# A routed-expert block on one core: the sent-row buffer cleared whole during attention from ScalarE's queue, y stores issued by ScalarE, output stores behind all unit loads

### What does this kernel compute?

```python
x = x + tanh(g_xattn) * mlstm(layernorm(x), ctx, ctx)          # 8 heads of 32, causal, per sequence
z = layernorm(x)
logits = einsum('btd,ed->bte', z, gate_w)
_, idx = top_k(logits + lb_bias, 2)                            # 2 of 8 experts for each row
w = sigmoid(take_along_axis(logits, idx)); w = w / (sum(w) + 1e-6)
hidden = square(relu(einsum('nd,ehd->neh', z, w1)))            # 256 -> 256 in each expert
moe = sum over the 2 chosen of w * (hidden @ w2[e])
shared = square(relu(z @ cfc)) @ cproj                         # one more expert, for every row
x = x + tanh(g_ffn) * (moe + shared)
```

### What was edited?

- Clears: SP no longer clears behind each expert. ACT's queue clears all of `xs`: 36 transfers of 512 KB (4 KB for each partition), two after each of the heads 0 to 5 of batches 1 to 3, and one of 256 KB before them. POOL waits for all of them before the first send. `blank` is four times as wide.
- Unit table: SP reads 8 of 23 entries before the first unit load and the others one by one between later loads.
- y stores: ACT issues them, each after the `unit_high` of three units later. Output stores stand on SP behind all 23 unit loads.
- Gather buffers: 8 in place of 4.
- Shared expert: ACT does `square(0)` and `square_high(0)` right after `relu(0)`; PE does `down(0)` and `places(3)` before `up(2)`; DVE does `square_low(0)` before the last `choose`, and `row_low(3)` before `place(3)`.
- DVE: `weigh` is split into `pick` and `weigh` and goes into the unit loop (u = 3, 4), `returns` is split into `match_blocks` and `return_rows` (u = 6, 7).
- Some semaphores are merged, without a change in what waits for what.

```diff
-XB, YB, HB, GB = 4, 6, 4, 4
+XB, YB, HB, GB = 4, 6, 4, 8
-Y_LAG, ADD_LAG, OUT_LAG = 7, 15, 18
+ADD_LAG, EARLY = 15, 8
+CLEAR = 4 * P
...
-        blank = sb("blank", [P, D])
+        blank = sb("blank", [P, CLEAR // P * D])
...
-            sp.wait_ge(blank_ok, 1)
-            clear(slice(E * REGION, E * REGION + UNIT))
             turn_rows(0)
...
-            sp.wait_ge(ends_ok, 1)
-            for e in range(E):
-                clear(bass.ds(sp.value_load(row_end[0:1, e:e + 1], min_val=0, max_val=E * REGION), UNIT))
             sp.wait_ge(table_ok, 1)
-            row0 = [sp.value_load(row_tab[u:u + 1, 0:1], min_val=0, max_val=E * REGION) for u in range(NU)]
-            sp.wait_ge(cleared, 16 * (E + 1))
+            row0 = [first_row_of(u) for u in range(EARLY)]
             sp.wait_ge(sent, 16 * 2 * C * B)
-            for v in range(CHUNKS + OUT_LAG):
...
+            for u in range(NU):
+                if u >= XB:
+                    sp.wait_ge(u_up, u - XB + 1)
+                sp.dma_start_transpose(xu[:, u % XB].rearrange("p t k s -> p (t k) s"),
+                                       xs.bitcast(BF16)[bass.ds(row0[u], UNIT), :]).then_inc(l_unit[u % XB], 16)
+                if XB - 1 <= u < NU - EARLY + XB - 1:
+                    row0.append(first_row_of(u + EARLY - XB + 1))
+            for t in range(CHUNKS):
+                store(t)
...
+            gp.wait_ge(cleared, 16 * (E * REGION // CLEAR + 1))
             for b in range(B):
                 gp.wait_ge(slot_ok, b + 1)
...
             router(3)
+            down(0)
+            places(3)
             up(2)
-            places(3)
-            down(0)
             down(1)
...
+            def clear(i):
+                s.dma_start(xs[i * CLEAR:(i + 1) * CLEAR].rearrange("(p j) d -> p (j d)", p=P), blank[:]).then_inc(cleared, 16)
+
+            CLEARS = E * REGION // CLEAR // (HG * (B - 1))
...
+                    if b == 1 and j == 0:
+                        act.wait_ge(route_const, 1)
+                        s.dma_start(xs[E * REGION:].rearrange("(p j) d -> p (j d)", p=P), blank[:, 0:UNIT // P * D]).then_inc(cleared, 16)
                     head_exp(b, j)
+                    if b >= 1 and j < CLEARS:
+                        clear(HG * CLEARS * (b - 1) + 2 * j)
+                        clear(HG * CLEARS * (b - 1) + 2 * j + 1)
...
             relu(0)
+            square(0)
+            square_high(0)
             copy_x(3, (2, 3))
             first_root(1, 3, mvB_ok, B - 1)
-            square(0)
             normaliseB(3, 0)
             normaliseB(3, 1)
             row_high(3)
-            square_high(0)
...
                 if u < NU:
                     unit_high(u)
+                if u >= 3:
+                    store_y(u - 3)
                 if u >= 2:
                     unit_y(u - 2)
+            store_y(NU - 2)
             unit_y(NU - 1)
+            store_y(NU - 1)
...
+            square_low(0)
             read_logits(3)
             choose(3)
+            row_low(3)
             place(3)
-            v.tensor_copy(row_end[:], cum[0:1, B - 1, C - 1, :]).then_inc(ends_ok, 1)
-            row_low(3)
-            square_low(0)
+            square_low(1)
             tables()
-            square_low(1)
             square_low(2)
...
-            weigh()
             accumulate(3)
...
                 if u == 3:
-                    returns()
+                    pick()
+                if u == 4:
+                    weigh()
+                if u == 6:
+                    match_blocks()
+                if u == 7:
+                    return_rows()
```

More of the change, by code:

```diff
@@ L248, in gated_block @@
         ones_v_ok, zero_ok, sel_ok = sem("ones_v_ok"), sem("zero_ok"), sem("sel_ok")
-        k_hi_ok, q_hi_ok, q_lo_ok, neg1_ok, decay_wide_ok, gate_lo_ok, head_rows_ok = (
-            sem(n) for n in ("k_hi_ok", "q_hi_ok", "q_lo_ok", "neg1_ok", "decay_wide_ok", "gate_lo_ok", "head_rows_ok"))
+        k_hi_ok, q_hi_ok, q_lo_ok, neg1_ok, decay_wide_ok, gate_lo_ok = (
+            sem(n) for n in ("k_hi_ok", "q_hi_ok", "q_lo_ok", "neg1_ok", "decay_wide_ok", "gate_lo_ok"))
         k_lo_ok = [sem(f"k_lo_ok{b}") for b in range(B)]
         am_hi_ok, am_rest_ok, neg_m_ok = sem("am_hi_ok"), sem("am_rest_ok"), sem("neg_m_ok")
-        zero2_ok = sem("zero2_ok")
         l_pad = [sem(f"l_pad{h}") for h in range(HG)]
@@ L281, in gated_block @@
         y_ok = sem("y_ok")
-        blank_ok, ends_ok, cleared = sem("blank_ok"), sem("ends_ok"), sem("cleared")
-        diag_ok, blocks_psum, slot_y_ok = sem("diag_ok"), sem("blocks_psum"), sem("slot_y_ok")
+        cleared = sem("cleared")
+        blocks_psum, slot_y_ok = sem("blocks_psum"), sem("slot_y_ok")
         block = es.enter_context(nc.Block())
@@ L321, in pad_group @@
                     sp.dma_start(q_pad[r:r + DH, :, hg * 4 + h, :], qT2[r:r + DH, :, b, hg, :]).then_inc(l_pad[hg], 16)
-            sp.wait_ge(zero_ok, 1)
-            sp.wait_ge(zero2_ok, 1)
+            sp.wait_ge(zero_ok, 2)
             sp.wait_ge(q_hi_ok, KC)
@@ L370, in store, with first_row_of @@
                 sp.dma_start(out[t // C, t % C * P:(t % C + 1) * P], x_all[:, t // C, t % C]).then_inc(stored, 16)
-            sp.wait_ge(ends_ok, 1)
-            for e in range(E):
-                clear(bass.ds(sp.value_load(row_end[0:1, e:e + 1], min_val=0, max_val=E * REGION), UNIT))
+            def first_row_of(u):
+                return sp.value_load(row_tab[u:u + 1, 0:1], min_val=0, max_val=E * REGION)
             sp.wait_ge(table_ok, 1)
-            row0 = [sp.value_load(row_tab[u:u + 1, 0:1], min_val=0, max_val=E * REGION) for u in range(NU)]
-            sp.wait_ge(cleared, 16 * (E + 1))
+            row0 = [first_row_of(u) for u in range(EARLY)]
             sp.wait_ge(sent, 16 * 2 * C * B)
-            for v in range(CHUNKS + OUT_LAG):
[L380 to L388, removed]
+            for u in range(NU):
[7 more added lines that the diff above has]
+                store(t)
             sp.wait_ge(stored, 16 * CHUNKS)
@@ L535, in _ @@
             g.iota(unit_no_i[:], [[0, 1]], base=0, channel_multiplier=1)
-            g.memset(blank[:], 0.0).then_inc(blank_ok, 1)
+            g.memset(blank[:], 0.0)
             g.iota(unit_row_i[:], [[1, NU]], base=0, channel_multiplier=0)
@@ L776, in _ @@
             pe.wait_ge(decay_wide_ok, 1)
-            pe.wait_ge(head_rows_ok, 1)
+            pe.wait_ge(sel_ok, 2)
             mm(bank[7][:, 0:4 * B], head_rows[:],
@@ L880, in _ @@
                 if u == 2:
-                    pe.wait_ge(diag_ok, 1)
+                    pe.wait_ge(table_ok, 2)
                     pe.wait_ge(acc_ok, 3)
@@ L1095, in unit_y, with store_y @@
                 s.activation(y_sb[:, u % YB].rearrange("p j d -> p (j d)"), bank[4 + u % 2][:], ACT.Copy).then_inc(u_y, 1)
+            def store_y(u):
+                act.wait_ge(u_y, u + 1)
+                s.dma_start(ys[u * UNIT:(u + 1) * UNIT].rearrange("(j p) d -> p j d", p=P), y_sb[:, u % YB]).then_inc(y_out[u % YB], 16)
             act.wait_ge(lo_ok, B * KC)
@@ L1338, in place, with pick @@
                 v.tensor_copy(slot[:, b], pos[:, 0:2, 0:C]).then_inc(slot_ok, 1)
-            def weigh():
+            def pick():
                 dve.wait_ge(probs_ok, 1)
@@ L1346, in weigh @@
                     step(v.tensor_reduce(prob_k[:, :, b], picked[:], AX.X, ALU.add))
+            def weigh():
                 step(v.tensor_scalar(prob_k[:], prob_k[:], 1.0, None, ALU.add))
@@ L1375, in tables, with match_blocks @@
                 v.tensor_scalar(row_tab[:], block_of[:], float(E * BLOCKS), float(UNIT), ALU.min, ALU.mult).then_inc(table_ok, 1)
-                v.tensor_scalar(unit_diag[:], ident[0:NU, 0:NU], block_of[0:NU], None, ALU.mult).then_inc(diag_ok, 1)
-            def returns():
+                v.tensor_scalar(unit_diag[:], ident[0:NU, 0:NU], block_of[0:NU], None, ALU.mult).then_inc(table_ok, 1)
+            def match_blocks():
                 flat = slot[:].rearrange("p b k c -> p (b k c)")
@@ L1384, in returns, with return_rows @@
                                      bank[2][:, 0:NU].unsqueeze(1).to_broadcast([P, 2 * CHUNKS, NU]), ALU.is_equal))
+            def return_rows():
+                flat = slot[:].rearrange("p b k c -> p (b k c)")
                 step(v.tensor_tensor(same_block[:], same_block[:], unit_row[:].unsqueeze(1).to_broadcast([P, 2 * CHUNKS, NU]), ALU.mult))
```

11 lines of the change are left out of this document (2 added, 9 removed).

### Where does the old version spend its time?

How to read it: one execution, slowest core, us unless ns; L and a number is a source line. 1 busy time by engine, 2 the same in 40 slices (tenths; PEclk the granted TensorE clock), 3 DMA queues, 4 the chain that set the end, 5 groups by cost and what they waited for, 6 DMA issues and landing times.

```text
span 305.5 us, 5646 instructions
## 1 busy us (share of the span) xinstructions
PE 214.5 (70%) x1833; PEld 178.0 (58%) x1852; DVE 202.8 (66%) x466; ACT 133.8 (44%) x232; POOL 140.2 (46%) x178
## 2 busy tenths in 40 slices
PE   0376039979998799799991759830799999987100
PEld 0253028969887789788960626520587888766100
DVE  7794873566997946898899467770276556477343
ACT  2666423423454265238027736400375666645100
POOL 4897243522288459136655738300000032666772
PEclk9999555989999579979688576995699999999855
DMA  5999800333233011601612717711897889999774
GB/s 157 369 182 150 267 1 2 76 99 105 40 134 105 8 29 31 110 0 36 174 65 74 156 52 188 260 35 24 149 148 172 225 197 116 267 284 287 209 224 121
DMA packets 71276, 40.68 MB, mean 133 GB/s; under 512 B 52560, under 2 KB 67024, under 8 KB 71248
## 3 DMA queue, kind: packets, MB, share of 16 engines
q1 hardware_dynamic: 68176, 31.93, 44.8%
q0 software_dynamic: 3072, 8.39, 10.3%
HBM read 15.40 MB, written 14.68 MB: 98 GB/s over the span
## 4 chain that ended last, share of the span: by engine, by line
PE 35%; DVE 14%; DMA 13%; SPq 8%; issue 6%; POOL 1%; POOLq 0%; ACT 0%; DVEq 0%
PE bank L827 7%; PE bank L675 7%; PE bank L840 6%; DMA qT<-xs 5%; DMA kT<-ys,slot_y 5%; PE bank L664 5%; SPq L376 3%; PE bank L720 2%; DMA ys<-heads 2%; SPq L349 2%; SPq L374 1%; SPq L353 1%; PE bank L652 1%; PE bank L804 1%; PE bank L650 1%
## 5 line engine op out<-in xcount | busy, mean ns | idle before, releaser
L593 POOL DMA_INDIRECT kT<-ys,slot_y x32 | 32.8, 1025 | 73.3 <-DMA ys<-heads 62.2
L827 PE MATMUL bank<-qT,w_hi 128*128 128x256 bf16 x184 | 33.3, 283 | 17.4 <-DMA qT<-xs 17.3
L675 PE MATMUL bank<-vaug,heads 128*128 128x33 f32 x256 | 36.7, 292 | 6.7 <-DVE h_sum L1248 6.7
L675 PEld LDWEIGHTS bank<-vaug,heads 128*128 128x128 f32 x256 | 35.2, 213 | 7.6 <-issue 7.4
L954 ACT ACTIVATE heads<-bank 128x512 f32<-128x512 f32 x32 | 19.0, 594 | 45.9 <-PE bank L654 28.2
L1209 DVE SCALAR_TENSOR_TENSOR heads<-bank,heads 128x512 f32<-128x512 f32 x32 | 22.0, 689 | 24.8 <-PE bank L664 19.1
L1489 DVE TENSOR_TENSOR vaug<-vaug 128x512 f32<-128x512 f32 x23 | 15.9, 689 | 28.6 <-ACT vaug L1085 28.6
L1085 ACT ACTIVATE vaug<-bank 128x512 f32<-128x512 f32 x23 | 13.7, 597 | 40.3 <-PE bank L827 40.2
L664 PE MATMUL bank<-q_pad,kT 128*128 128x128 bf16 x384 | 30.5, 236 | 1.0 <-issue 0.2
L827 PEld LDWEIGHTS bank<-qT,w_hi 128*128 x184 | 17.9, 101 | 21.6 <-issue 19.0
L664 PEld LDWEIGHTS bank<-q_pad,kT 128*128 128x128 bf16 x384 | 27.7, 107 | 4.8 <-issue 1.7
(11 more groups left out here) (238 smaller groups left out, 538.1 us busy)
## 6 DMA issues: line engine op xcount, KB each, us to landing
ys<-heads SPq DMA_DIRECT2D x23, 256.0 KB, 3.8
w_stage<-experts SPq DMA_DIRECT2D x9, 512.0 KB, 4.5
xs<-blank SPq DMA_DIRECT2D x9, 256.0 KB, 3.0
x_all<-x SPq DMA_DIRECT2D x4, 512.0 KB, 7.3
w_hi<-ctxT SPq DMA_DIRECT2D x4, 512.0 KB, 8.0
vaug<-ctx SPq DMA_DIRECT2D x16, 128.0 KB, 3.9
q_pad<-qT SPq DMA_DIRECT2D x32, 64.0 KB, 2.0
out<-x_all SPq DMA_DIRECT2D x16, 128.0 KB, 3.0
```

Source lines behind the costliest of these rows:

```text
L593: g.indirect_dma_start(out=y_tok[:, t % GB, k, :], out_offset=None, in_=ys[0:DONE[t] * UNIT], in_offset=bass.IndirectOffsetOnAxis(ap=slot_ ...
L675: last = mm(bank[4 + c // 2][:, at:at + DV], p_sb[:, j % PS, c * P:(c + 1) * P], vaug[:, b, c, j, :], start=True, stop=True)
L827: last = mm(bank[u % 2][:, h * UNIT:(h + 1) * UNIT], w[:, e, 0, k, h * P:(h + 1) * P], xu[:, u % XB, part, k, :], start=(k == 0 and m == 0 ...
```

### How long did it take before?

| | |
|---|---|
| median of 3 runs | 307.15 us |
| the profiled execution's own time | 307.3 us |
| its span, first to last instruction | 305.5 us |
| PE busy | 214.5 us (70%) |
| DVE busy | 202.8 us (66%) |
| POOL busy | 140.2 us (46%) |
| ACT busy | 133.8 us (44%) |
| written to HBM | 14.68 MB |

### Did it help?

Run time went down by 4.6%.

| | before | after |
|---|---|---|
| median, 4 runs each on one chip | 306.67 us | 293.83 us |
| lowest to highest | 305.95 to 307.71 | 289.98 to 297.22 |
| the profiled execution's own time / its span | 307.3 / 305.5 | 293.81 / 292.1 |
| first matmul of the first unit | 215.57 | 198.05 |
| from there to the end of the span | 89.9 | 94.0 |

The ratio is 0.954, with an interval of 0.944 to 0.964: faster by 12.8 us. The forecast of 285 missed by 9 us, inside the range of 277 to 299. The last two lines of the table say more: the first half gained more than forecast, and the unit stage, forecast to become 6.9 us shorter, became 4.1 longer.

The account below looks back on a forecast made before the run. Bound by SP's own queue before the first unit, then by SP's single order of loads and stores. PE start 200.4 + stage 79.0 + contention 4 = 283.4 span, with 1.8 around it 285.2 us; range 277 to 299.

Parts of the forecast that it names:

- First term: Before the routed experts' first unit: PE starts at 200.4 in place of 215.57, -15.2 us.
- The clears: On ACT's queue in batches 1 to 3: 58.5 us at 327 GB/s, ending with other traffic at 152.
- rival 2: Clears before the sends land late: 295 us at 280 GB/s, slower below 233; chance 0.13 partly late, 0.06 below 233.
- ACT in attention: Clear issues of 0.5 us on ACT show at five heads, delaying attention by about 2 us.
- Rival 3: ACT becomes the bound in attention at 1.21 us an issue: 298 us if half shows; chance 0.06.
- Second term: Unit stage: 79.0 + 4 us in place of 89.9, -6.9, as loads no longer stand behind output stores.
- contention: In the denser unit stage, transfers slow each other: 4 us taken, bounds 0 and 10.9.
- Rows 8 and 9: Profile rows of the unit stage: a load lands in 3.4 us beside y stores alone, 6.8 beside gathers as well.
- rival 1: Unit stage keeps its 89.9 us because full engines, not SP's order, hold the loads back: 292 us; chance 0.18.

Follow-up runs that it names:

- early_only: The changed kernel with y stores and output stores back on SP in one order with the unit loads, and four gather buffers; 287.47 us, ratio 0.935.
- y_on_sp: The changed kernel with the y stores issued by SP again, each behind the unit load of seven units later; 287.33 us.
- xb8: The changed kernel with eight unit-load buffers in place of four, loads issued up to seven units ahead; 286.17 us, ratio 0.929.
- xb8_y_sp: The changed kernel with eight unit-load buffers and y stores on SP, each behind the unit load of eleven units later; 291.20 us, ratio 0.953.
- xb8_early_y: The changed kernel with eight unit-load buffers and each y store issued by ACT right after its y tile; 281.36 us, ratio 0.913.

### Why was the prediction right, and where it was not?

**First term, -15.2 forecast, -17.5 measured.** SP's instructions were the path, and sends were late next, as written; the two kernels that undo one piece each confirm their prices. The 2.3 us too little are three small differences: the sends began at 182.22 instead of 183.1, since ACT's issues delayed attention by less than the 2 us taken; from the first to the last of them took 9.3 us instead of 10.1; and the last one landed 2.40 us after its start instead of 3.3. PE started at 198.05, not 200.4. That start moves by itself: 196.7 to 203.9 us in the profiles whose early part is the same, so that a closer hit than this would have been luck.

**The clears.** Forecast 58.5 us of full engines at 327 GB/s, cleared by 152. Measured: their packets took 62.2% of the 16 engines' 82 us, 51.0 us for 19.14 MB, so 375 GB/s for full engines; cleared by 146.4. The row that was chosen, with the same tile and direction, was nearer than the 233 GB/s of the first loads, and rival 2 did not come. But its point was near: with only 1.58 us of room before batch 3, a few us more of clears would have shown one for one.

**ACT in attention.** An issue took 0.45 us at the median (0.5 taken). The last head comes at 146.76 instead of 144.61, and the head at 72.41, ahead of the 36 clears, was already 1.0 us late: 1.1 us of delay, 2 forecast. Rival 3 did not come.

**Second term, -6.9 forecast, +4.1 measured.** This step failed, in two places. First, "Loads no longer stand behind output stores" was priced as a gain; early_only and y_on_sp, with and without that order, have the same median. Second, contention was bounded by "0 and 10.9 (nothing gained)": a loss was left out without a reason that excluded it. By the prediction's own sum contention measured 15.0 us (94.0 less 79.0), where 4 were taken. Rows 8 and 9 gave the sign: landing doubled as soon as a second queue, the gathers', ran beside the loads, with single loads at 9.4 us, and the change added a third while it left the loads' lead at three units, 7.9 us. Loads then landed after up to 18.5 us, and PE waited 7.0 us for them; how the rest of the 15.0 divides is not shown. The 83.0 us of the sum are about what the stage takes once the loads have their lead (83.1 in xb8), or with the y stores on SP (82.7 in y_on_sp). The prediction's own test said it: wrong "if unit loads take over 8 us to land from the first gather on", and they did. That the time still fell inside 277 to 299 is owed to rival 1, for which the range had room, and not to this term.

**Rival 1**, 292 us, is nearest to what happened, but by another mechanism than the one that it names. It held that moving the stores to ACT makes no difference; it made one of 5 to 6.5 us, to the worse.

**What was costed at nothing and cost nothing:** the 15 table loads between unit loads, and the pieces of the weights and return slots in the unit loop: PE is busy 29.77 of the 30 us from 200 to 230.

### What carries over to other kernels?

A queue's own instructions are worth their full length where nothing else is late, and they add up; look for them first. Before stores are moved to another issuer to free a queue, compare the landing time of the loads that a compute engine waits for with their lead: if the stretch is near full DMA, give the loads more lead in the same edit. Then look whether the engine still waits for them: that wait, and not the DMA share, set the slower kernels apart here, but for xb8_y_sp with its late gathers. Where a bound is set for contention, let it reach below nothing gained.

### What did the runs show of the hardware?

- With loads, y stores and gathers issued by three engines, and loads issued three units ahead, 173 to 198 GB/s went through from 236 to 260, against 276 to 285 with more lead (xb8, xb8_early_y) or with the y stores on SP (y_on_sp, early_only), at a DMA share of 1.00 or above in all. A high share does not say that the rate is high.
- A unit load's issue on SP, 1.23 us, grew to 5.65 us in the stretch where loads took 11 to 18.5 us to land: the issuer is held up as well. What holds it is not shown.
- Clears of 4 KB per partition, beside attention, took engine time at about 375 GB/s for full engines.
